# Graph attention on 4096 nodes: score matmuls with a contiguous operand and a permuted PSUM write, and attention matmuls reordered

## What was changed

The score matmul reads 512 consecutive keys of `x1T_split`, which lie as (w, a, j) = 4 x 4 x 32, and writes them into the bank as (a, w, j), through a permuted access pattern on the output. A bank then holds 128 keys of each of the four quadrants rather than 256 of two. `add_adj` becomes two instructions per chunk, one for each bank, with a semaphore step for each; the matrix in DRAM is laid out on the host to suit (`bank_order`), and the waits on `s_ready` and `s_product` count banks. In `attend` the order of the matmuls goes from HI, LO, HI, LO to HI, HI, LO, LO.

```diff
+SB = 2 * SC
-    row_max_of = little("row_max_of", [P, SC])
+    row_max_of = little("row_max_of", [P, SB])
 ...
-                need(pe, s_ready, SC * t + c - 1)
                 for b in range(2):
+                    need(pe, s_ready, SB * t + 2 * c + b - 3)
                     for h in range(HALVES):
-                        done = three_passes(s_bank[2 * (c % 2) + b],
+                        done = three_passes(s_bank[2 * (c % 2) + b].rearrange("p (a w j) -> p w a j", a=QUADS, j=S),
                                             lambda part: z_tile[:, slot, part, h, :],
-                                            lambda part: x1T_split[:, h, part, :].rearrange(
-                                                "p (c w a j) -> p c a w j", c=SC, w=WC, a=QUADS, j=S
-                                            )[:, c, b * QUADS // 2:(b + 1) * QUADS // 2, :, :],
+                                            lambda part: x1T_split[:, h, part, c * SCW + b * BANK:
+                                                                   c * SCW + (b + 1) * BANK]
+                                            .rearrange("p (w a j) -> p w a j", a=QUADS, j=S),
                                             h == 0, h == HALVES - 1)
-                done.then_inc(s_product, 1)
+                    done.then_inc(s_product, 1)
 ...
                 for piece in range(PP * c, PP * (c + 1)):
-                    for k in range(GT):
-                        jt = piece * GT + k
-                        pe.matmul(o_bank[slot][:, :], pT_split[:, piece % 4, HI, k, :], rhs_split[:, jt, :, :],
-                                  start=(jt == 0), stop=False)
-                        done = pe.matmul(o_bank[slot][:, D:2 * D], pT_split[:, piece % 4, LO, k, :],
-                                         rhs_split[:, jt, HI, :], start=False, stop=(jt == TILES - 1))
+                    for first in range(0, GT, 2):
+                        for part in (HI, LO):
+                            for k in (first, first + 1):
+                                jt = piece * GT + k
+                                if part == HI:
+                                    pe.matmul(o_bank[slot][:, :], pT_split[:, piece % 4, HI, k, :],
+                                              rhs_split[:, jt, :, :], start=(jt == 0), stop=False)
+                                else:
+                                    done = pe.matmul(o_bank[slot][:, D:2 * D], pT_split[:, piece % 4, LO, k, :],
+                                                     rhs_split[:, jt, HI, :], start=False, stop=(jt == TILES - 1))
                     done.then_inc(pv_done, 1)
 ...
-                hold(dve, "vector", s_product, SC * t + c + 1)
-                dve.tensor_tensor_reduce(out=scores[:, slot, c * SCW:(c + 1) * SCW],
-                                         in0=s_pair[c % 2].rearrange("p b n -> p (b n)"),
-                                         in1=adj_ring[:, c % AR, :],
-                                         scale=1.0, scalar=-3.0e38, op0=ALU.add, op1=ALU.max,
-                                         accum_out=row_max_of[:, c:c + 1]).then_inc(s_ready, 1)
+                for b in range(2):
+                    hold(dve, "vector", s_product, SB * t + 2 * c + b + 1)
+                    dve.tensor_tensor_reduce(out=scores[:, slot, c * SCW:(c + 1) * SCW]
+                                             .rearrange("p (a n) -> p a n", a=QUADS)[:, :, b * P:(b + 1) * P],
+                                             in0=s_bank[2 * (c % 2) + b].rearrange("p (a n) -> p a n", a=QUADS),
+                                             in1=adj_ring[:, c % AR, b * BANK:(b + 1) * BANK]
+                                             .rearrange("p (a n) -> p a n", a=QUADS),
+                                             scale=1.0, scalar=-3.0e38, op0=ALU.add, op1=ALU.max,
+                                             accum_out=row_max_of[:, 2 * c + b:2 * c + b + 1]).then_inc(s_ready, 1)
 ...
+    def bank_order(a):
+        return a.reshape(-1, SC, QUADS, 2, WC // 2, S).transpose(0, 1, 3, 2, 4, 5).reshape(a.shape)
 ...
-        "adj": np.ascontiguousarray(score_order(adj)).reshape(TILES, P, N),
+        "adj": np.ascontiguousarray(bank_order(score_order(adj))).reshape(TILES, P, N),
```

More of the change, by code:

```diff
@@ L347, in _ @@
             for c in range(AR, SC):
-                sp.wait_ge(s_ready, c - AR + 1)
+                sp.wait_ge(s_ready, 2 * (c - AR + 1))
                 load_adj(0, c)
@@ L352, in _ @@
             for c in range(AR):
-                sp.wait_ge(s_ready, SC + c - AR + 1)
+                sp.wait_ge(s_ready, 2 * (SC + c - AR + 1))
                 load_adj(1, c)
@@ L371, in feed @@
                 if ahead >= 2:
-                    sp.wait_ge(s_product, SC * (t + 1))
+                    sp.wait_ge(s_product, SB * (t + 1))
                     sp.dma_start(z_tile[:, slot].bitcast(F32), z_dram[t + 2]).then_inc(z_loaded[slot], 16)
@@ L378, in feed @@
                 if ahead >= 1:
-                    sp.wait_ge(s_ready, SC * (t + 1) + 1)
+                    sp.wait_ge(s_ready, SB * (t + 1) + 2)
                     load_adj(t + 1, 2)
@@ L383, in feed @@
                 if ahead >= 1:
-                    sp.wait_ge(s_ready, SC * (t + 1) + 2)
+                    sp.wait_ge(s_ready, SB * (t + 1) + 4)
                     load_adj(t + 1, 3)
@@ L390, in feed @@
                     for c in range(AR):
-                        sp.wait_ge(s_ready, SC * (t + 1) + c + 3)
+                        sp.wait_ge(s_ready, SB * (t + 1) + 2 * c + 6)
                         load_adj(t + 2, c)
@@ L930, in add_adj @@
                 dve.wait_ge(adj_loaded[c % AR], 16 * (SC // AR * t + c // AR + 1))
-                hold(dve, "vector", s_product, SC * t + c + 1)
-                dve.tensor_tensor_reduce(out=scores[:, slot, c * SCW:(c + 1) * SCW],
-                                         in0=s_pair[c % 2].rearrange("p b n -> p (b n)"),
-                                         in1=adj_ring[:, c % AR, :],
-                                         scale=1.0, scalar=-3.0e38, op0=ALU.add, op1=ALU.max,
-                                         accum_out=row_max_of[:, c:c + 1]).then_inc(s_ready, 1)
+                for b in range(2):
[7 more added lines that the diff above has]
+                                             accum_out=row_max_of[:, 2 * c + b:2 * c + b + 1]).then_inc(s_ready, 1)
             def whole_max(t, slot):
-                dve.wait_ge(s_ready, SC * (t + 1))
+                dve.wait_ge(s_ready, SB * (t + 1))
                 dve.tensor_reduce(chunk_max[:, :], row_max_of[:, :], AX_X, ALU.max).then_inc(max_found, 1)
```

## The program it belongs to

```python
agg = adj @ x
x = layernorm(x + relu(agg @ W.T + b))
q, k, v = x @ Wq.T + bq, x @ Wk.T + bk, x @ Wv.T + bv
a = q @ k.T / 16 + adj + adj
x = layernorm(x + softmax(a, axis=-1) @ v)
```

## The kernel as it stood

| | before |
|---|---|
| median of 3 runs (lowest to highest) | 1211.13 us (1209.8 to 1213.26) |
| the profiled execution: time, span | 1211.37 us, 1209.7 us |
| TensorE busy (PE), weight loads (PEld) | 97%, 83% of the span |
| VectorE, ScalarE, GpSimd busy | 67%, 41%, 50% |
| mean granted TensorE clock | 0.992 of full speed |
| 660 to 1190 us (530 us): PE, DVE, ACT, POOL busy | 526.12, 376.64, 216.03, 228.45 us |
| chain that ended last: PE's share | 90% |

### Profiler output for the unedited kernel

One profiled execution on the slowest core, in us unless ns is written; L12 is line 12 of the kernel. 1 busy time (PEld: TensorE's weight loads), 2 busy tenths in 40 slices (PEclk: granted clock), 3 DMA queues, 4 the chain that ended last, 5 costly groups with the idle time before them and its releaser, 6 DMA issues.

```text
span 1209.7 us, 22226 instructions
## 1 busy us (share of the span) xinstructions
PE 1176.3 (97%) x6266; PEld 1003.1 (83%) x6266; DVE 813.1 (67%) x1384; ACT 496.4 (41%) x741; POOL 600.5 (50%) x1086
## 2 busy tenths in 40 slices
PE   7999999999999999899999999999999999999985
PEld 7888888888888887788888888888888888888874
DVE  6666566566565685767767767767767767767764
ACT  6534334333332572343343343343343343343351
POOL 0277777777777530343443443443444443444443
PEclk9999999999999999899999999999999999999997
DMA  8666766766765588789889988889789789788882
GB/s 257 219 217 213 232 208 219 232 212 217 232 213 172 150 245 227 189 206 210 210 198 218 209 199 220 205 205 214 205 209 217 198 210 211 203 213 209 203 169 48
DMA packets 153000, 249.33 MB, mean 206 GB/s; under 512 B 16560, under 2 KB 111536, under 8 KB 152976
## 3 DMA queue, kind: packets, MB, share of 16 engines
q1 hardware_dynamic: 148416, 236.58, 74.1%
q0 software_dynamic: 4560, 12.46, 3.2%
HBM read 160.89 MB, written 20.97 MB: 150 GB/s over the span
## 4 chain that ended last, share of the span: by engine, by line
PE 90%; DMA 2%; DVE 2%; issue 2%; ACT 1%; POOL 1%; SPq 1%; ACTq 0%; DVEq 0%; POOLq 0%
PE o_bank L470 20%; PE o_bank L577 18%; PE s_pair L410 11%; PE s_pair L412 11%; PE s_pair L411 11%; PE o_bank L472 10%; PE o_bank L579 9%; ACT z_raw L707 1%; DMA dealt<-scores 1%; DMA z_tile<-z_scratch 1%; SPq L364 0%; DMA adj_ring<-in_adj 0%; DMA x_raw<-in_xT 0%; DVE pT L954 0%; DVE pT_split L802 0%
## 5 line engine op out<-in xcount | busy, mean ns | idle before, releaser
L577 PE MATMUL o_bank<-rhs_split,pT_split 128*128 128x512 f32 x1024 | 365.2, 395 | 9.6 <-DVE pT_split L802 6.1
L470 PE MATMUL o_bank<-rhs_split,a_split 128*128 128x512 f32 x1024 | 362.1, 399 | 0.0
L1170 POOL TENSOR_TENSOR pT_split<-pT,pT_split 128x512 fp32r<-128x512 f32 x126 | 163.4, 1297 | 372.3 <-ACT pT_split L749 371.5
L579 PE MATMUL o_bank<-rhs_split,pT_split 128*128 128x256 f32 x1024 | 288.5, 282 | 0.0
L472 PE MATMUL o_bank<-rhs_split,a_split 128*128 128x256 f32 x1024 | 287.6, 281 | 0.0
L749 ACT ACTIVATE pT_split<-pT 128x512 fp32r<-128x512 f32 x252 | 145.5, 624 | 324.9 <-DVE pT L954 324.1
L577 PEld LDWEIGHTS o_bank<-rhs_split,pT_split 128*128 128x128 f32 x1024 | 193.4, 189 | 54.6 <-POOL pT_split L1170 8.6
L470 PEld LDWEIGHTS o_bank<-rhs_split,a_split 128*128 128x128 f32 x1024 | 192.4, 188 | 47.8
L675 ACT ACTIVATE a_split<-a_raw 128x1024 fp32r<-128x1024 f32 x128 | 135.5, 1061 | 212.7 <-DMA a_raw<-in_adjT 175.4
L802 DVE TENSOR_TENSOR pT_split<-pT,pT_split 128x512 fp32r<-128x512 f32 x126 | 128.8, 1022 | 118.8 <-ACT pT_split L749 118.8
L410 PE MATMUL s_pair<-x1T_split,z_tile 128*128 128x512 f32 x512 | 207.0, 404 | 0.2 <-DMA z_tile<-z_scratch 0.2
(11 more groups left out here) (111 smaller groups left out, 1079.5 us busy)
## 6 DMA issues: line engine op xcount, KB each, us to landing
a_raw<-in_adjT SPq DMA_DIRECT2D x128, 512.0 KB, 6.0
adj_ring<-in_adj SPq DMA_DIRECT2D x128, 512.0 KB, 5.2
dealt<-scores SPq DMA_DIRECT2D x512, 128.0 KB, 4.0
z_scratch<-z_stage SPq DMA_DIRECT2D x32, 256.0 KB, 3.3
z_tile<-z_scratch SPq DMA_DIRECT2D x32, 256.0 KB, 3.7
x_raw<-in_xT SPq DMA_DIRECT2D x8, 512.0 KB, 4.3
resid<-in_x SPq DMA_DIRECT2D x32, 128.0 KB, 2.3
x_scratch<-normed POOLq DMA_DIRECT2D x32, 128.0 KB, 2.2
```

The costliest lines, as they stand in the source:

```text
L470: pe.matmul(o_bank[slot][:, :], a_split[:, slot, c, HI, cols], rhs_split[:, jt, :, :], start=(jt == 0), stop=False)
L577: pe.matmul(o_bank[slot][:, :], pT_split[:, piece % 4, HI, k, :], rhs_split[:, jt, :, :], start=(jt == 0), stop=False)
L579: done = pe.matmul(o_bank[slot][:, D:2 * D], pT_split[:, piece % 4, LO, k, :], rhs_split[:, jt, HI, :], start=False, stop=(jt == TILES - 1))
L1170: pool.tensor_tensor(pT_split[:, PP * c % 4, LO], turned[:, 0:GT], pT_split[:, PP * c % 4, HI].bitcast(F32), ALU.subtract).then_inc(pT_lo_ ...
```

## Timing with the edit

New time over old: 1.0046, so close to no change.

The changed kernel takes 1217.07 us (median of ten runs, 1215.02 to 1220.12) against 1211.22 us for the kernel before in the same runs: a ratio of 1.0046, 95% interval 1.0033 to 1.0059. It is slower by about 6 us, where 9 us less were forecast. The profiled execution took 1215.02 us, its span 1213.0 us, with a mean granted clock of 0.993; it was the fastest of the ten, 2 us under their median.

A forecast was written before the change was run, and what follows sets the result against it. The prediction took TensorE to bound the attention stage: 1211.1 us, less 10.0 for the score matmuls' contiguous read, plus 0.8 for the attention grouping, made 1201.9 us, stated as 1202 us, range 1198 to 1215 us.

The forecast's parts named there:

- TensorE bounds the stage, so the change is worth the spacing of the matmuls times their number.: Attention stage: TensorE, busy 526 of 530 us, sets the time; gains equal the change in matmul start spacing times their number.
- VectorE has some 6 us free in a tile of 22, so 5 us more would not be felt.: VectorE's adds, eight per tile in place of four: 5.2 us more per tile fits the free time; TensorE should not feel it.
- Reading one run of keys in place of sixteen gives back 6.5 ns a score matmul, and the PSUM write, which now has the sixteen runs, is mostly hidden.: Score matmuls: contiguous operand read saves 6.5 ns x 1,536 = 10 us; the cost of the broken PSUM write is mostly hidden.
- Taking the attention matmuls in twos by shape brings nothing, or loses 0.8 us.: Attention matmuls: grouping by shape should bring nothing; 0.75 ns x 1,024 = 0.8 us lost.
- The way to the slower side that was named, a PSUM write that costs twice the broken read: Score matmuls: broken PSUM write costs 13 ns against 6.5 for the read, giving 1222 us; chance of slower overall 0.18.
- the two that were worked out for a costly write: Score matmuls' PSUM write: total time 1212 us if it costs as much as the broken read, 1222 us if twice.

## Looking back

### Why the prediction was wrong

The main cause: the change split VectorE's add, and VectorE's adds stand in a loop through VectorE, ScalarE and the DMAs that was already as long as TensorE's work. Put into the old kernel alone, the split took it from 1212.77 to 1219.74 us. Taken out of the changed kernel alone, the time went from 1217.07 back to 1211.65 us, which is 0.999 of the kernel before. The part of the loop in which three of the four adds of a tile stand took 15.73 us with one add per chunk and 15.95 us with two; 0.22 us in each of 32 tiles is 7 us.

- **"TensorE bounds the stage, so the change is worth the spacing of the matmuls times their number."** This step failed. TensorE was indeed busy for 526 of 530 us, but a busy engine is not the only bound: the loop through the maximum, exponential, deal, transposes, low parts and adds took 22.62 us a tile, and TensorE 22.65. With the loop kept and the matmuls made faster (the changed kernel with one add) the time stayed at 1211.65 us. The hint was there: VectorE's waits before the change named ScalarE and the DMAs almost alone, and TensorE for 2 us in 530. An engine that follows a slower one must wait for it somewhere; VectorE did not.
- **"VectorE has some 6 us free in a tile of 22, so 5 us more would not be felt."** This step failed as well, and it made the sign wrong. The 6 us were waits inside the loop (1.3 us for ScalarE's high part, three times; about 2 us for the deal), which an add put behind them cannot use. The adds themselves cost far less than the 5 us allowed: eight of 682 ns in place of four of 1,217 ns take 0.08 us more per chunk, 0.3 us a tile. But at three of the four places that 0.08 us lengthened the lap. With two of the adds put into those very waits, by order alone, the changed kernel took 1198.51 us.
- **"Reading one run of keys in place of sixteen gives back 6.5 ns a score matmul, and the PSUM write, which now has the sixteen runs, is mostly hidden."** The mechanism was right and the size low: the spacing went from 235.5 to 227 ns, 8.5 ns x 1,536 = 13 us of TensorE time. Where the loop lets it through it is there: with two adds a tile moved ahead of VectorE's waits for ScalarE in both kernels, the old one took 1210.31 us and the changed one 1198.51 us, 11.8 us less.
- **"Taking the attention matmuls in twos by shape brings nothing, or loses 0.8 us."** It agrees with the traces: eight pairs took 2.78 us mixed and 2.77 us in twos. No run took it alone.
- **The way to the slower side that was named, a PSUM write that costs twice the broken read**, was not the one that came: the write costs nothing that shows, and the kernel was slower all the same. That its time lies between the two that were worked out for a costly write is chance.

Still open: why the lap with the split was longer in the old kernel than in the changed one (23.03 against 22.83 us). The adds do not make the difference (15.94 and 15.95 us for the part they stand in); the part through the exponential and the deal does (7.06 against 6.93 us in the mean of 22 laps), and why it varies was not tried. In the times the two are not clearly apart (ratios to the kernel before of 1.0058 and 1.0046, with intervals that overlap).

### What to carry to other kernels

Before crediting a gain on the busiest engine, follow one lap of the engines that feed it: if they hardly ever wait for the busiest engine, a loop of theirs is about as long as its work, and a gain on either one alone is not paid out. Idle time of an engine that works in order is free only for work that is ordered into the wait; in this kernel an instruction put behind it lengthened the loop by its full cost. When a chain changes from 90% of one engine to another engine's "issue", look at what that engine waits for before calling it the cause.

### What the runs showed of the hardware

- A float32r matmul of 512 columns whose PSUM output is written in 16 runs of 32 elements starts every 227 ns, against 229 ns for a contiguous output in the projections: no cost of the broken write shows at this run length. With the 16 runs on the moving operand and a contiguous output it started every 235.5 ns, 8.5 ns more. The Trainium skill, in "PSUM — Partial Sum Buffer", section "Specifications (TRN2)", says that any non-contiguous access pattern slows matmuls significantly; no slowing shows here, and the measurement decides.
- The add with a running maximum took 682 ns for 512 elements and 1,217 ns for 1,024, whether the half was written as one run (the split put into the old kernel) or as four runs of 128 (the changed kernel). From one add to the next VectorE instruction, one of 1,024 took 1.14 us and two of 512 took 1.22 us.
